# Two first weight quarters of the main pass go to buffers of their own, in an attention and mixture-of-experts layer on 8 cores

## The diff under test

In the loop over prefix stages, after stage A of the next stage has been emitted and ahead of DE, the last prefix stage now also loads the first quarter of Wv to `s_w4` and of Wg to `s_w5`. The load to `s_w4` waits for all that VectorE, ScalarE and TensorE have been given so far, the load to `s_w5` for the transposes of the first half of the rows and for TensorE. The first main stage then finds `wu_pref` set, as the second did before, and no longer asks for these two quarters through the slots.

```diff
         xnm = stage_A_xpose(blks, (te, te.n))
+        if st == cfg.NPST - 1:
+            g_dma(s_w4[:, :, :], _rearr(Wv[:, 0:512]),
+                  wait=[(ve, ve.n), (sc, sc.n), (te, te.n)], sem=gs4)
+            g_dma(s_w5[:, :, :], _rearr(Wg[:, 0:512]),
+                  wait=[(tg[0], tg[0].n), (te, te.n)], sem=gs5)
+            wu_pref[0] = ((s_w4, (gs4, gs4.n)), (s_w5, (gs5, gs5.n)))
         stage_DE(True, tpms, epar=cpar)
```

## What the kernel has to compute

```python
xn = _layernorm(x, axis=-1)                     # x: [4, 4096, 1024]
# attention: 4 heads, key 256 and value 512 a head
q = xn @ Wq; k = xn @ Wk; v = xn @ Wv           # Wv, Wg: [1024, 2048]
g = log_sigmoid(xn @ Wgk1 @ Wgk2 + bgk2) / 16   # gate of every key column
# S_t = exp(g_t) * S_{t-1} + k_t^T v_t ;  o_t = scale * q_t @ S_t   (in chunks)
o = o * rsqrt(mean(o * o) + 1e-5) * rms_w       # a head
attn = (o * silu(xn @ Wg)) @ Wo
# feed-forward: z = LN(relu(LN(xn @ W1[e] + b1)) @ W2[e] + b2), top 2 of 4 by a gate
x = x + attn + sum_e w_e * z_e + xn
```

## The kernel as it stood

| | before |
|---|---|
| time, median of 3 runs | 2717.87 us (2717.86 to 2720.12) |
| profiled execution, its own time | 2721.01 us |
| its span, slowest core (of 2697.6 to 2719.4) | 2719.4 us |
| TensorE matmul busy | 1533.5 us, 56% |
| VectorE busy | 951.4 us, 35% |
| ScalarE busy | 881.1 us, 32% |
| chain that ended last | PE 48%, DVE 20%, DMA 11%, ACT 9%, issue 8% |
| DMA, mean over the span | 57 GB/s |

### Its profile

One profiled execution on the slowest core, in us unless ns is written; L12 is line 12 of the kernel. 1 busy time (PEld: TensorE's weight loads), 2 busy tenths in 40 slices (PEclk: granted clock), 3 DMA queues, 4 the chain that ended last, 5 costly groups with the idle time before them and its releaser, 6 DMA issues.

```text
span 2719.4 us, 25538 instructions; the slowest of 8 cores (2697.6 to 2719.4 us)
## 1 busy us (share of the span) xinstructions
PE 1533.5 (56%) x6272; PEld 581.1 (21%) x6272; DVE 951.4 (35%) x2139; ACT 881.1 (32%) x1617; POOL 107.1 (4%) x152
## 2 busy tenths in 40 slices
PE   0291538344689056649776662099436556966850
PEld 0040103111234022213222220044112212322210
DVE  2432434253401233433245253431233331254253
ACT  1410731153223232304453433213412313533531
POOL 1000000000000000000010000000000001000000
PEclk9696759676799588869887875599767878978975
DMA  8041235122153311027373634133411005545213
GB/s 128 0 78 27 36 48 88 30 39 32 16 78 63 59 19 24 16 41 115 55 120 66 105 48 120 39 47 48 77 27 20 16 16 86 85 77 92 48 33 123
DMA packets 258285, 155.32 MB, mean 57 GB/s; under 512 B 173016, under 2 KB 242648, under 8 KB 258144
## 3 DMA queue, kind: packets, MB, share of 16 engines
q0 software_dynamic: 84576, 94.96, 22.7%
q1 hardware_dynamic: 168960, 41.96, 8.6%
q10 hardware_dynamic: 4608, 16.78, 1.9%
HBM read 198.04 MB, written 8.39 MB: 76 GB/s over the span
## 4 chain that ended last, share of the span: by engine, by line
PE 48%; DVE 20%; DMA 11%; ACT 9%; issue 8%; DVEq 2%; SPq 1%; ACTq 0%; POOL 0%; POOLq 0%
PE pa L291 21%; PE pb L291 19%; PE pf L291 7%; DVE s_bb L547 4%; DMA s_kgT<-s_kgs 3%; DMA s_gx<-x_tm 3%; DVE s_kgs L669 2%; ACT s_S L787 2%; DMA s_ogf<-s_ogc 2%; ACT s_sg L471 2%; DVEq L64 2%; DVE s_z L937 1%; DVE s_z L943 1%; DMA s_w<-W 1%; ACT s_bb L540 1%
## 5 line engine op out<-in xcount | busy, mean ns | idle before, releaser
L291 PE MATMUL pa<-s_w,s_xn 128*128 128x512 bf16 x1280 | 330.7, 405 | 392.5 <-DVE s_v L639 241.0
L291 PE MATMUL pb<-s_w,s_xn 128*128 128x512 bf16 x1280 | 312.5, 388 | 6.2 <-DMA s_w<-W 6.2
L291 PEld LDWEIGHTS pa<-s_w,s_xn 128*128 128x128 bf16 x1280 | 124.6, 102 | 562.7 <-issue 441.6
L291 PE MATMUL pf<-s_w,s_ogf 128*128 128x512 bf16 x512 | 143.5, 450 | 131.1 <-DMA s_ogf<-s_ogc 131.1
L291 PE MATMUL pa<-s_w,s_hfm 128*128 128x512 bf16 x512 | 128.2, 395 | 74.4 <-DMA s_hfm<-s_h 64.5
L291 PEld LDWEIGHTS pb<-s_w,s_xn 128*128 128x128 bf16 x1280 | 122.7, 100 | 166.8 <-issue 38.1
L547 DVE TENSOR_TENSOR_SCAN s_bb<-c_os,s_bb 128x128 f32<-128x128 f32 x256 | 108.8, 425 | 108.9 <-ACT s_bb L540 83.0
L857 DVE TENSOR_TENSOR s_mcol<-s_scol 128x8 f32<-128x8 f32 x16 | 2.7, 167 | 404.9 <-ACT s_jb L917 404.3
L669 DVE TENSOR_SCALAR s_kgs<-s_kd,s_eb 128x128 bf16<-128x128 bf16 x256 | 65.1, 254 | 166.7 <-DMA s_kgT<-s_kgs 108.1
L291 PE MATMUL pb<-s_w,s_hfm 128*128 128x512 bf16 x512 | 122.4, 382 | 0.0
L787 ACT ACTIVATE s_S<-pf 128x512 bf16<-128x512 f32 x128 | 76.4, 597 | 92.6 <-PE pf L291 81.7
(11 more groups left out here) (176 smaller groups left out, 2194.4 us busy)
## 6 DMA issues: line engine op xcount, KB each, us to landing
s_w<-W POOLq DMA_DIRECT2D x32, 1024.0 KB, 13.0
s_w<-Wv_p POOLq DMA_DIRECT2D x8, 1024.0 KB, 17.0
s_w<-Wv POOLq DMA_DIRECT2D x8, 1024.0 KB, 14.7
s_w<-Wg POOLq DMA_DIRECT2D x8, 1024.0 KB, 11.4
s_w<-Wo POOLq DMA_DIRECT2D x8, 1024.0 KB, 10.3
s_gx<-x_tm ACTq DMA_DIRECT2D x16, 512.0 KB, 4.2
out<-s_jf ACTq DMA_DIRECT2D x16, 512.0 KB, 2.9
s_xt<-xp_tm POOLq DMA_DIRECT2D x4, 1024.0 KB, 11.0
```

The source lines that it names most:

```text
L291: ret = e.matmul(out=o, lhsT=l, rhs=r, start=st, stop=sp)
```

## Expected

The prediction took TensorE to bound the first main stretch, with evictions hidden behind it. Its terms, 11.66 − 0.66 + (3.51 − 1.89) = 12.6 us, gave a forecast of 2705.2 us, with a range of 2699 to 2712.

## Timing with the edit

The kernel now needs 0.52% less time.

| | before | after |
|---|---|---|
| time, median of 10 runs each | 2719.86 us | 2707.35 us |
| ratio | 1 | 0.9948, 95% interval 0.9937 to 0.9959 |
| span of the profiled execution, slowest core | 2719.4 us (core 1) | 2706.3 us (core 3) |
| idle of TensorE ahead of `pa<-s_w,s_xn` | 392.5 us | 378.1 us |

The kernel became faster by 0.52%, 14 us by the ratio (0.41 to 0.63%). One of the ten runs before and four of the ten after were slow, in the four with the cores of one die at a lower clock; the medians take them in and the ratio leaves them out, so the medians alone would give 0.9954. The last row of the table counts every wait ahead of a projection in the whole program; the one that this change is about is 11.66 us of it.

What follows compares the result with a forecast made beforehand.

Steps and rivals of the forecast that it cites:

- the wait of 11.66 us: First main stretch: TensorE idles 11.66 us for Wg's second quarter, issued only at 776.43 us; the change was to remove this.
- the slow start: First main stretch, behind that wait: the first eight matmuls take 3.51 us and were to take 1.89.
- The term of 0.66 us: Start of Wg's second quarter: a 0.66 us TensorE wait, read from the second main stretch, was to remain.
- counter-case: State update and scans: loads hold up VectorE and ScalarE, costing 16 us and ending at 2721 us; slower given 0.03.
- the two loads left 458 to 500 us: Before the state update: removing the two moved loads from 458 to 500 us frees nothing that waits.
- Not given back: After the first main stretch: the chain is TensorE through the K projection, then key transposes, so the gain stays.

## Afterwards

### Why the prediction was right

**The cause.** The kernel became 0.52% faster (ratio 0.9948, 0.9937 to 0.9959) because one load of weights no longer waits for its slot. Weights come in quarters of a matrix, 1 MB each, through four slots. Before, Wg's first quarter was asked for 290 us ahead of its first use and took one of the slots meanwhile. The slots go round in the order of asking, so the fourth load after it, Wg's second quarter, was bound to that slot and could go out only when the first quarter's matmuls were done: at 776.43 us on the slowest core. TensorE had nothing to multiply until it landed, 11.66 us of idle time. With Wg's first quarter in a buffer of its own the load goes out at 625.69 us, 149 us ahead of its use, and the wait is gone. Four runs show that this is the cause: with Wg's first quarter alone moved the time was 2708.61 us (ratio 0.9955, 0.9939 to 0.9971), with Wv's first quarter alone moved 2718.95 (0.9996, 0.9985 to 1.0007), with neither moved but Wg's first quarter asked for only in its turn 2704.39 (0.9948, 0.9931 to 0.9964), and with both moved and the load held back as before 2719.78 (1.0008, 0.9991 to 1.0025). The time follows that wait, and not where the two moved loads run.

**The sum.** The prediction took 12.6 us off 2717.87 and so forecast 2705.2: the wait of 11.66 less a remaining 0.66, and 1.62 us for eight matmuls that ran in 3.51 us instead of 1.89 behind it. From the small loads of stage B (gates and scans) to the end of the projections the slowest core of after needs 13.5 us less than that of before. Two terms held: the wait of 11.66 us vanished, and so did the slow start. The term of 0.66 us was wrong. It was read from the second main stage, at 1821.42 us, as the wait "at the same step", the start of Wg's second quarter. But that row is the third of the eight groups of Wg's first quarter. Both matmul output banks then hold a group of Wg, and TensorE waits until ScalarE's `s_silu` has emptied one; ScalarE's first `s_silu` comes behind a table load of 1.28 us (at 1819.28 us). Such a wait stands at the same place in the first main stage too, in the timeline of TensorE of the kernel before:

```profile
765.37 1.89 PE L291 MATMUL pa<-s_w,s_xn 128*128 128x512 bf16 x8 [0.55 <-ACT s_silu L644]
```

It is 0.55 us after as well, so it was never part of the change. At the start of the second quarter itself, in the second main stage of the kernel before, the same view has no bracket, so no wait:

```profile
1831.78 1.89 PE L291 MATMUL pa<-s_w,s_xn 128*128 128x512 bf16 x8
```

Without that term the sum is 11.66 + 1.62 = 13.3 us, against 13.5 in the trace and 14.1 (11.2 to 17.1) by the ratio of the times. The wrong place cost little since the wait read there is small; a wait belongs to a tile by its place in the order, and the releaser in the bracket (ScalarE, not a load) was the sign.

**The slow start.** The eight matmuls behind the wait run at half speed, as at 706.55 us before, where TensorE had waited 50.56 us for VectorE to empty an output bank: 3.57 us for eight. The granted clock was 0.64 of full speed in the 4 us from 788 us and 1.00 in the 8 us behind them; read with the two levels of 1.2 and 2.4 GHz, the lower one held for part of the first 4 us. The Trainium skill, "TensorE: Matmul & The Clock Gate", Part 1, What's actually happening, says that the array falls to 1.2 GHz when idle and comes back to 2.4 GHz once it is busy; the traces agree: three groups of eight in a row start at 787.55, 790.90 and 792.63 us, 419 ns a matmul in the first and 216 ns in the second.

**The moved loads.** The prediction's counter-case was that the loads now let out at 575 us and those that follow hold up VectorE and ScalarE in the state update and the scans, for 16 us. They did not. The windows of the state update and of stage B up to the projections (us: length, busy time of PE, PEld, DVE, ACT, POOL, clock, DMA share, GB/s), before:

```profile
575.34:621.98 46.64, 37.52 (x128) 9.48 (x128) 16.26 (x64) 38.22 (x64) 0.00 (x1) 0.94 0.12 23
621.98:706.55 84.57, 22.51 (x120) 8.38 (x121) 37.23 (x105) 26.04 (x25) 3.94 (x6) 0.58 0.18 26
```

and after:

```profile
574.26:620.93 46.67, 37.52 (x128) 9.45 (x128) 16.88 (x64) 38.27 (x64) 1.76 (x2) 0.94 0.48 68
620.93:705.50 84.57, 22.40 (x121) 8.35 (x122) 37.23 (x105) 26.08 (x25) 5.69 (x8) 0.58 0.37 51
```

The DMA share rises from 0.12 to 0.48 and from 0.18 to 0.37, and both stretches are as long as before. In the first ScalarE is busy for 38 of 47 us; in the second VectorE's scans and ScalarE's exponentials follow one another, and wait for no load. The one wait for a load there, TensorE's for the small gate weights, is 8.79 us before and 8.83 after. Nor did it help that the two loads left 458 to 500 us: from the first load of the last prefix stage's Wk to the small loads of stage B it is 194.18 us before (427.80 to 621.98) and 194.16 after (426.77 to 620.93). The run with only Wv's first quarter moved lets out both loads at 575 us too, and takes the time of before.

**Not given back.** The prediction said that behind the projections the chain is TensorE and then the key transposes, so nothing would take the gain. The eight key transposes take 57.80 us before and 58.98 us after; the rest of the program, 888.89 us to the end before and 874.35 us to the end after, is 1830.5 and 1832.0 us. The 1.4 us between them are less than what the late cores of one execution differ by in that stretch (1825.2 to 1830.5 us before, 1826.2 to 1832.0 after).

### What to carry to other kernels

With slots that go round in the order of asking, ask in the order of use: a piece asked for early holds its slot until it has been used, and the load that is bound to the same slot, not the early piece, shows the wait. The Trainium skill, "Perfetto Trace Analysis", Optimization Strategy, says that a gap that repeats can mean too little SBUF for the next tile. Here the gap came once, 11.7 us, and one line that asks later removed it with the slots as they were (2704.39 us against 2719.6), so look at the order of asking before adding buffers. To know what an early load is worth, put its single wait back.

### What the runs showed of the hardware that was not expected

Eight DMA transposes of the normalised rows, which wait for nothing but their data, took 15.94 us before and 25.79 us after, from the start of the first to the end of the last, the wait for the second half of the rows included. After, the two 1 MB loads from GpSimd's queue run beside the last of them. The timelines of the queue of SyncE, of before:

```profile
564.69 15.94 SPq L406 DMA_TRANSPOSE s_xn<-s_xntm  x8
```

of after:

```profile
563.60 25.79 SPq L406 DMA_TRANSPOSE s_xn<-s_xntm  x8
```

and with no load moved and Wg's first quarter asked for later:

```profile
564.11 15.98 SPq L406 DMA_TRANSPOSE s_xn<-s_xntm  x8
```

The slowest of the eight took 3.3 us to land before and 16.4 us after. In the three other runs that let out loads at about 575 us the eight took 24.8 to 26.5 us. The Trainium skill, "DMA: Bandwidth & Descriptors", Issuing engines are not separate DMA queues, says that DMAs run on the same 16 DMA engines whichever engine issued them; the traces fit that, though no run tells these engines from other shared parts. It cost nothing here, since the rows are read only after the state update, at 626.92 us before and 625.92 after.

In each pair of cores one ended 14 to 23 us behind the other, and not the same one in both executions; before, the late core's wait for Wg was 11.66 us where the early one's was 8.89 (cores 1 and 0). Why, no run here shows.
